# Moving one small pair of matmuls on TensorE from behind expert 7 to behind expert 8

**Profiler page.** How to read it: one execution, slowest core, us unless ns; L and a number is a source line. 1 busy time by engine, 2 the same in 40 slices (tenths; PEclk the granted TensorE clock), 3 DMA queues, 4 the chain that set the end, 5 groups by cost and what they waited for, 6 DMA issues and landing times.

```text
span 243.3 us, 4514 instructions; the slowest of 8 cores (236.4 to 243.3 us)
## 1 busy us (share of the span) xinstructions
PE 192.3 (79%) x1380; PEld 144.6 (59%) x1380; DVE 189.1 (78%) x361; ACT 169.2 (70%) x312; POOL 8.0 (3%) x24
## 2 busy tenths in 40 slices
PE   0285899988999877746367998999919999994954
PEld 0263566657888634423156877888808888882332
DVE  0469979999788999999956858899990888655392
ACT  2259788878988887755648895899923877854460
POOL 5000000000000000000011210000000000000000
PEclk9999999999999999999959999999977888887566
DMA  5999940000780000000008984454000000000001
GB/s 136 294 301 364 314 179 1 4 0 0 229 291 4 1 0 0 3 0 0 0 3 263 299 311 167 172 182 168 3 0 0 3 0 0 4 0 1 0 0 43
DMA packets 4514, 22.75 MB, mean 93 GB/s; under 512 B 894, under 2 KB 1292, under 8 KB 2316
## 3 DMA queue, kind: packets, MB, share of 16 engines
q1 hardware_dynamic: 4348, 22.47, 27.4%
q10 hardware_dynamic: 144, 0.01, 0.1%
HBM read 22.21 MB, written 0.26 MB: 92 GB/s over the span
## 4 chain that ended last, share of the span: by engine, by line
PE 43%; DVE 26%; issue 14%; ACT 11%; DMA 4%; DVEq 1%; ACTq 0%; SPq 0%
PE bank L327 15%; PE bank L504 9%; PE bank L517 8%; DVE w_split_sb L1187 4%; DMA head<-in_first 4%; DVE room L1042 3%; PE bank L322 3%; DVE room L1249 2%; ACT room L779 2%; DVE room L1126 2%; DVE room L1183 2%; PE bank L530 2%; DVE room L1224 2%; DVE room L1121 2%; PE bank L611 2%
## 5 line engine op out<-in xcount | busy, mean ns | idle before, releaser
L678 ACT ACTIVATE room<-bank,vb_act 128x256 f32<-128x256 f32 x72 | 30.2, 476 | 14.2 <-PE bank L327 13.9
L517 PE MATMUL bank<-w_split_sb,room 128*128 128x256 f16 x312 | 38.3, 283 | 2.1 <-DVE room L1183 1.4
L327 PE MATMUL bank<-parts 128*128 128x256 f16 x192 | 28.9, 308 | 12.1 <-ACT parts L628 8.3
L504 PE MATMUL bank<-hT_hi,w_split_sb 128*128 128x256 f16 x224 | 37.2, 293 | 0.3 <-ACT room L784 0.3
L517 PEld LDWEIGHTS bank<-w_split_sb,room 128*128 128x128 f16 x312 | 31.4, 101 | 7.1 <-issue 2.6
L779 ACT ACTIVATE room<-bank,b_sb 128x256 f32<-128x256 f32 x56 | 23.3, 467 | 17.6 <-PE bank L504 16.2
L327 PEld LDWEIGHTS bank<-parts 128*128 128x128 f16 x192 | 20.8, 111 | 17.1 <-issue 13.2
L327 PE MATMUL bank<-room,parts 128*128 128x256 f16 x144 | 21.5, 272 | 8.0 <-DVE room L1126 8.0
L1183 DVE TENSOR_TENSOR room<-room 128x1024 f16<-128x1024 f32 x13 | 15.9, 1221 | 15.4 <-ACT room L784 15.2
L322 PE MATMUL bank<-pre,ident_in 128*128 128x512 f16 x72 | 23.7, 384 | 4.4 <-DVE room L1054 4.4
L504 PEld LDWEIGHTS bank<-hT_hi,w_split_sb 128*128 128x128 f16 x224 | 23.7, 107 | 4.6 <-issue 0.5
(11 more groups left out here) (191 smaller groups left out, 298.6 us busy)
## 6 DMA issues: line engine op xcount, KB each, us to landing
main<-in_w SPq DMA_DIRECT2D x10, 1024.0 KB, 12.4
head<-in_w SPq DMA_DIRECT2D x4, 1024.0 KB, 8.0
head<-in_first SPq DMA_DIRECT2D x2, 768.0 KB, 9.5
head<-in_first SPq DMA_DIRECT2D x2, 512.0 KB, 8.7
pre<-in_wgT SPq DMA_DIRECT2D x1, 1024.0 KB, 13.5
pre<-in_wuT SPq DMA_DIRECT2D x1, 1024.0 KB, 15.4
pre<-in_wdT SPq DMA_DIRECT2D x1, 1024.0 KB, 16.2
head<-in_uw SPq DMA_DIRECT2D x1, 768.0 KB, 13.5
```

The source lines that it names most:

```text
L327: last = mm(sum_m(gt, n, m), weights[:, gt, k, m * P:(m + 1) * P], values[:, k], start=(first and k + m == 0), stop=True, skip_group_check ...
L504: last = mm(p_up[e % 2][half][:, f % 2 * TOK:(f % 2 + 1) * TOK], w1_part(e, part)[:, k, f * P:(f + 1) * P], states[:, k], start=(i + k == ...
L517: last = mm(p_dn(e, t), values[:, e % 2, f, t * P:(t + 1) * P], w2_part(e, part)[:, f], start=(i + f == 0), stop=(i == 2 and f == KF - 1), ...
L678: last = A(values[:, n % of, m], sum_m(gt, n, m), ACT.Tanh, bias=vb_act[:, gt * KD + m:gt * KD + m + 1], scale=0.5 / SUM_SCALE)
```

**Timings so far.**

- median time of three runs: 245.65 us
- time of the profiled execution: 245.04 us
- span of its slowest core (core 2): 243.3 us
- spans of the 8 cores: 236.4 to 243.3 us
- TensorE busy (matmul): 192.3 us, 79%
- VectorE busy: 189.1 us, 78%
- ScalarE busy: 169.2 us, 70%
- mean granted TensorE clock, cores 0 to 7: 0.917, 0.915, 0.913, 0.910, 0.942, 0.942, 0.903, 0.916
- magnitudes on VectorE (L1224), 6 of them: 1.21 us each

**Computes.**

```python
x = x + _L0_ffn_ref(_L0_cond_ref(...), ...)      # a GRU over time, then the 14 experts below
x = x + _L1_ffn_ref(_L1_cond_ref(x, ...), w_gate, w_up, w_down)

def _L0_ffn_ref(h, gate_w, w1, b1, w2, b2):      # every expert is computed for every token
    hh = gelu(einsum('nd,edf->nef', x, w1) + b1)         # first product  (up)
    all_out = einsum('nef,efd->ned', hh, w2) + b2        # second product (down)
    ...                                                  # two of the 14 are weighted and added

def _weight_quant(w):                            # last layer: three matrices of 1024 x 256
    scale = 1.0 / clip(mean(abs(w)), 1e-5)       # the mean needs the sum of all magnitudes
    wq = clip(round(w * scale), -1.0, 1.0) / scale
```

**Patch.**

`weight_sums` is called behind `down(8)`, ahead of `up(10, 0)`, and no longer behind `down(7)`, ahead of `up(9, 0)`. Its waits and its matmuls are the same, and no other engine's stream changes.

```diff
@@ tensor engine, loop over the experts @@
                     last_down()
                     break
                 down(e)
-                if e == 7:
+                if e == 8:
                     weight_sums()
                 if e == 1:
                     turn_gates()
```

**After the run.** The kernel now needs 5.4% less time.

The changed kernel takes 232.17 us (median of four runs, 231.7 to 245.89 us); the kernel before took 244.92, 245.65, 251.3 and 251.95 us in the same comparison. Executions of either kernel come in a fast and in a slower state, and the ratio counts only runs taken as fast (two before, three after): 0.9459 with a 95% interval of 0.9411 to 0.9507, so 5.4% or 13.3 us faster. The profiled execution took 232.41 us, with core spans of 228.5 to 230.9 us (before: 236.4 to 243.3 us).

The account below looks back on a forecast made before the run. The prediction took a circle of waits between TensorE and VectorE around experts 7 and 8 to bound the kernel. An earlier start of 6.7 us plus about 1 us at full clock took 245.65 to 238.0 us, range 234.0 to 240.8 us.

Parts of the forecast that it names:

- circle of waits: Around experts 7 and 8: TensorE stands 5.43 us at the sums for VectorE, which then idles 7.23 us; neither is slack.
- Expert 10's first product: After the moved sums: starts at about 183.2 us instead of 189.86 us, the sums being reached at about 182.2 us.
- VectorE was said not to give the gain back: From expert 9 on: VectorE finds hidden values ready at 182.1 us and needs about 5.5 us per expert.
- 6.7 us: At first product 10: its earlier start, about 183.2 us instead of 189.86 us.
- the clock of the rest: Behind expert 9: granted clock stays 0.81, 6.30 us per pair, gain 5.6 to 7.7 us; held for likelier.
- the alternative: Behind expert 9: 0.81 follows from stop and restart; four pairs at 5.24 us save another 4 us, about 235 us.
- the tail: From the start of the last second product to the end: keeps its length.
- about 1 us for one pair at full clock ahead of the 0.81: Behind first product 10: a clock of 0.81 beginning at 190 us, not 177, makes the gain 7.7 us.
- The way to a slower kernel that was named: TensorE without a pause: 0.81 some 40 us earlier costs about 8 us more, near 247 us; slower by over 2%: 0.02.
- The reason that the prediction gave for that alternative: Four pairs behind expert 9: 0.81 is a consequence of the stop and restart; without it a gain of 10 to 11 us.

**Why the prediction was right in direction and too small in size.**

The main cause of the gain is that TensorE no longer stops for VectorE. It stood 5.43 us at the sums (the two small matmuls that were moved) behind expert 7's second product, because they needed VectorE's sixth magnitude reduction, which comes behind the accumulation of that same product. Behind expert 8's second product they are reached when the reduction is done: the idle time there is 0.16 us. The first comparison, 245.65 against 232.17 us, holds a difference of the clock besides. In a later one, with the granted clock at 1.00 from 195 to 207 us in both profiled executions, the kernel went from 240.2 to 232.4 us, 7.8 us. Three measurements show that the wait is the cause: with the sums left in their old place and the magnitudes reduced one step earlier the kernel took 232.3 us; with a stop of 4.92 us put into the changed kernel 239.7 us; with the old stop filled with 48 matmuls that nothing reads 238.2 us. The kernel before took 240.0 us on the chip of these three.

- The circle of waits (TensorE waits for VectorE, whose next work hangs on expert 9's first product, behind the wait) was read rightly. VectorE's idle time of 7.23 us went with TensorE's 5.43 us, and the two are one loss, not a sum.
- Expert 10's first product was to start at 183.2 us, with the sums reached just when the magnitudes are ready. It started at 183.11 us, in a trace in which expert 7's second product came 0.3 us later than in the trace before; the reduction was done 0.1 us ahead of expert 8's second product (182.42 and 182.51 us).
- VectorE was said not to give the gain back. In the changed kernel it never idles longer than 0.59 us between the sums and the second product of expert 12. From expert 10's first product to the last expert's second product TensorE takes 20.97 or 20.98 us at full clock, with the stop, with the stop filled and without it. That step held.
- That the stop costs more than its length was in the forecast 6.7 us (the earlier start of expert 10) only because the start times of the trace already had it; the prediction did not name it. In the later traces it is 2.4 of 7.6 us: behind the stop the granted clock was 0.50, the lower of the two levels (1.2 GHz), up to 186 us, and expert 9's first product took 4.60 us (188.54 - 183.94) instead of 2.62 us, the sums 0.98 instead of 0.58 us. By the times, filling the stop gave 1.8 us. The Trainium skill, "TensorE: Matmul & The Clock Gate", Part 1, "The HAM clock gate", says that an idle TensorE falls to 1.2 GHz and that activity brings 2.4 GHz back; the 0.50 behind the stop and the 1.00 from 190 us on agree with it.
- The step that failed is the clock of the rest. The prediction took it for likelier that the 0.81 of the first trace would stay behind expert 9, and priced the full clock as another 4 us, a gain of 10 to 11 us and about 235 us. In the profiled execution of the changed kernel the clock stayed at 1.00, and the median, 232.17 us, came out below the stated range, which ended at 234.0 us. In the four pairs (one expert's first and another's second product) this was 4.17 us, which the alternative had nearly right. But the tail, from the start of the last second product on, was to keep its length, and it fell by 1.5 us. Half of that, 0.76 us, is the last second product, in float32: 4.38 us at 0.81, 3.62 us at full clock. The rest is not attributed, as tails on cores at full clock range from 25.2 to 27.3 us in the later traces.
- The 0.81 belonged to that execution more than to the kernel: 42 later executions of the unchanged kernel, in two comparisons on two chips, all took between 239.21 and 241.92 us.
- That the forecast gain, 7.65 us (245.65 - 238.0), lies so near to the 7.8 us of the later comparison is in part chance. It was 6.7 us plus about 1 us for one pair at full clock ahead of the 0.81. In the later comparison there was no 0.81, so that 1 us did not exist, and the earlier start was worth 7.6 us: the low clock behind the stop cost 2.4 us there (16.27 - 13.89 us from one product to the other) and 1.8 us in the first trace (15.71 - 13.89). The 1 us was also too little for the lines that it came from: the 6.8 us from 183.2 to 190 us at full clock would have saved 1.4 us.
- The way to a slower kernel that was named, an 0.81 that comes some 40 us earlier because the load has no pause, did not show in seven of eight executions of the changed kernel (231.7 to 232.58 us). One took 245.89 us, with mean clocks of 0.873 to 0.886 on four cores. That the missing pause brought this is not shown: the kernel before, which has the pause, took 251.3 and 251.95 us in two of its four executions in that comparison.
- The reason that the prediction gave for that alternative, that 0.81 follows from stop and restart, failed too. In the later comparison the kernel before had the same stop of 5.43 us and ran at 1.00 from 195 to 207 us, and so did the changed kernel with a stop of 4.92 us put in. In the first trace cores 4 and 5 had the stop as well (5.42 and 5.43 us) and ran at 1.00, while the other six fell to 0.81. A stop alone is not enough for 0.81.

The kernel before fell from 245.65 to 240.2 us between the comparisons, by about as much as the first ratio holds beyond the 7.8 us. Between its two profiled executions (245.04 and 240.97 us) the four pairs shrink by 4.17 us with the clock and the tail by 1.0 us (28.3 and 27.3 us), while the part ahead of them grows by 1.3 us. What brought 0.81 on was not found. Whether the stop made it likelier in the first comparison stays open, since it didn't come back in any of the later profiled runs.

**What to carry to other kernels.**

A small instruction at the head of an engine's in-order stream costs the whole wait of what it needs; its own duration (0.58 us here) tells nothing of its price. Look for the wait that ends last on the full engine, ask which of its later work does not need the result, and put that work ahead; moving the producer one step earlier is worth the same (232.3 against 232.4 us). Price a stop of TensorE with the time behind it at low clock (here 1.8 to 2.9 us on the slowest cores, for stops of about 5 us), and compare traces only after the granted clock of the untouched stretch has been seen to be equal: 4.17 us of the first difference lay where the change did nothing.

**What the runs showed of the hardware that was not expected.**

Windows of TensorE in the first trace of the kernel before, cores 2 and 4, 195 to 201 us, columns: stretch, length, busy (matmuls), granted clock, DMA share, GB/s:

```profile
core 2: us, PE busy (x), PEclk, DMA share, GB/s
...
195.00:201.00 6.00, 6.00 (x48) 0.81 0.00 0
...
core 4: us, PE busy (x), PEclk, DMA share, GB/s
...
195.00:201.00 6.00, 6.00 (x58) 1.00 0.00 0
```

And from the timeline of core 4:

```profile
180.97 0.98 PE L493 MATMUL bank<-room,ones 128*128 128x3 f32 x4 [5.42 <-DVE room L1224]
...
210.51 3.62 PE L530 MATMUL bank<-head,room 128*128 128x256 f32 x16
```

Two cores at full load in the same execution: 48 matmuls in 6 us at 0.81, 58 at 1.00. From the sums to the last second product core 2 took 32.64 us (215.00 - 182.36) and core 4 29.54 us (210.51 - 180.97): 3.1 us. Cores 0 to 3, 6 and 7 stood at 0.81 there, cores 4 and 5 at 1.00.
